# Int8 attention: the four pieces of side work of a block move one place later in TensorE's order, and two turns of the shares follow each other

## The chip, the cores and the metric

The kernel runs on one core of one Trainium2 chip. The metric is the device time of one execution in microseconds (us); of several runs the median is given. The engines are TensorE (PE in the rows, with its weight loads as PEld), VectorE (DVE), ScalarE (ACT), GpSimd (POOL) and SyncE (SP). Each works through its own list of instructions in program order, and the kernel orders them against each other by semaphores that it writes itself.

## The reference

The program is four pairs of an attention-like layer and a feed-forward layer on 8 blocks of 128 tokens with 256 channels. The change lies in the third attention, which quantises its query and output projections to 8 bits:

```python
def _L2_xattn_ref(x, cond, mask, wq, bq, wk, bk, wv, bv, wo, bo):
    NUM_HEADS = 16
    ...
    q = _w8a8_linear(x, wq, bq).reshape(B, N, H, D).transpose(0, 2, 1, 3)
    k = (cond @ wk.T + bk).reshape(B, L, H, D).transpose(0, 2, 1, 3)
    v = (cond @ wv.T + bv).reshape(B, L, H, D).transpose(0, 2, 1, 3)
    scores = jnp.einsum('bhnd,bhld->bhnl', q, k) * inv_sqrt_d + mask[:, None]
    attn = jax.nn.softmax(scores, axis=-1)
    o = jnp.einsum('bhnl,bhld->bhnd', attn, v)
    o = o.transpose(0, 2, 1, 3).reshape(B, N, C)
    return _w8a8_linear(o, wo, bo)
...
x = x + _L2_xattn_ref(_layernorm(x, axis=-1), ctx_2048, mask_BxSxS2_ff0, ...)
```

`_w8a8_linear` rounds each row of its input and each row of its weight to 127 steps of that row's largest magnitude. Here D, the width of a head, is 16, and the mask is one of 128 x 128 per block.

## The kernel before

The whole program is one launch of stages, each closed by a barrier of all engines. The stage of this attention is `int8_attention`; keys, values and the rounded weights were made earlier. It goes through the 8 blocks (b = 0 to 7), one list per engine, and these are its pieces:

- **TensorE**: `scores(b)` (L1493, 8 products of 32 rows, for all 16 heads), then four times `turn(b, i)` (L1503, which transposes the shares of four heads) and `values(b, i)` (L1514, four products of the turned shares with the values). Between them stands what is called the side work here: `turn_z` (L1475) and `make_q` (L1482), which make the query of block b + 2, and `turn_o` (L1525) and `output` (L1531), the output projection of block b - 1. All four write to one PSUM bank, `ps_m`, one after the other.
- **ScalarE**: `exponent(b, n)` (L1579, eight heads at a time), `pt_copy(b, i)` (L1586, which takes turned shares out of PSUM), and the copies that belong to the side work: `zT_copy` (L1565), `q_copy` (L1572) and `oT_copy` (L1590). `turn(b, 0)` needs `exponent(b, 0)`, `turn(b, 2)` needs `exponent(b, 1)`, and `values(b, i)` needs `pt_copy(b, i)`. There are two buffers of turned shares.
- **VectorE**: for each block the mask pass and the row maxima (`mask_and_top`, L1639 and L1645, two each), the sum of x and the output of block b - 2 with the statistics (`add_output`, L1667), the rounded z of block b + 2 (`rounded_z`, L1627 and L1617 to L1621) and the normalised, rounded output of block b - 1 (`normalise`).
- **GpSimd**: subtracts the maxima (L1451, two per block) and adds the output's bias to x.

So `output(b - 2)`, made by TensorE while it works on block b - 1, releases `add_output(b - 2)` on VectorE; behind it stand `rounded_z(b + 2)`, which `turn_z(b + 2)` waits for, `normalise(b - 1)` and the mask pass of block b + 1. That pass leads by the maxima, the subtraction and `exponent(b + 1, 0)` to `turn(b + 1, 0)`.

Of the kernel before, what the change touches and what calls it, by code (L numbers as in the profile page):

```python
# [25 lines left out]
B, S, D = 8, 128, 256  # L26
# [1379 lines left out]
def int8_attention(nc, g, a, w):  # L1406

    HG = 8
    with Stage(nc, "att2") as st:
# [21 lines left out]
        with nc.Block(no_gpsimd_drain=True) as block:  # L1431

            @block.sync
            def _(sp):
                sp.dma_start(mask[:, :, :], a.by_name["mask_ff"].rearrange("b q k -> q b k")).then_inc(mask_in, 16)
# [27 lines left out]
            def _(pe):  # L1463
                def turn_z(b):
                    pe.wait_ge(z_ready, b + 1)
                    if b == 1:
                        pe.wait_ge(qT_ready, 1)
                    elif b == 2:
                        pe.wait_ge(qT_ready, 2)
                    elif b == 3:  # L1470
                        pe.wait_ge(qT_ready, 3)
                    elif b > 3:
                        pe.wait_ge(x_done, b - 3)
                    for c in range(DC):
                        mm = nc.tensor.transpose(ps_m[:, c * P:(c + 1) * P], z[:, b % 2, c * P:(c + 1) * P], g.ident[:, :])  # L1475
                    mm.then_inc(z_turned, 1)

                def make_q(b):
                    pe.wait_ge(zT_ready, b + 1)
                    for n in range(DC):  # L1480
                        for c in range(DC):
                            mm = nc.tensor.matmul(ps_m[:, n * P:(n + 1) * P], g.wqT2[:, c, n * P:(n + 1) * P], zT[:, c, :],  # L1482
                                                  start=(c == 0), stop=(c == DC - 1))
                    mm.then_inc(q_made, 1)
# [54 lines left out]
                for b in range(B):  # L1539
                    if b + 1 < B:  # L1540
                        scores(b + 1)
                    turn(b, 0)
                    if b + 2 < B:
                        turn_z(b + 2)
                    turn(b, 1)
                    values(b, 0)
                    if b + 2 < B:
                        make_q(b + 2)
                    turn(b, 2)
                    values(b, 1)  # L1550
                    if b:
                        turn_o(b - 1)
                    turn(b, 3)
                    values(b, 2)
                    if b:
                        output(b - 1)
                    values(b, 3)
                turn_o(B - 1)
                output(B - 1)

            @block.scalar
            def _(act):
                def zT_copy(b):
                    act.wait_ge(z_turned, b + 1)
                    nc.scalar.copy(zT[:, :, :].rearrange("p c t -> p (c t)"), ps_m[:, 0:D]).then_inc(zT_ready, 1)  # L1565

                def q_copy(b):
                    act.wait_ge(q_made, b + 1)
                    if b >= 2:
                        act.wait_ge(s_ready, b - 1)  # L1570
                    for n in range(DC):
                        ins = nc.scalar.activation(qT[:, n, b % 2, :], ps_m[:, n * P:(n + 1) * P], ACT.Identity,  # L1572
                                                   bias=w.bq[:, n:n + 1])
                    ins.then_inc(qT_ready, 1)

                def exponent(b, n):
                    heads = slice(n * HG, (n + 1) * HG)
                    act.wait_ge(e_ready, 2 * b + n + 1)
                    nc.scalar.activation(e[:, b % 2, heads, :], e[:, b % 2, heads, :], ACT.Exp).then_inc(p_ready, 1)  # L1579

                def pt_copy(b, i):
                    t = 4 * b + i
                    act.wait_ge(pt_turned, t + 1)
                    if t >= 2:
                        act.wait_ge(pv_done, t - 1)
                    nc.scalar.copy(pt[:, t % 2, :], ps_t[:, t % 2, :]).then_inc(pt_ready, 1)  # L1586

                def oT_copy(b):
                    act.wait_ge(o_turned, b + 1)
                    nc.scalar.copy(oT[:, :, :].rearrange("p c t -> p (c t)"), ps_m[:, 0:D]).then_inc(oT_ready, 1)  # L1590

                zT_copy(0)
                q_copy(0)
                zT_copy(1)
                q_copy(1)
                for b in range(B):
                    exponent(b, 0)
                    pt_copy(b, 0)
                    if b + 2 < B:
                        zT_copy(b + 2)  # L1600
                    pt_copy(b, 1)
                    exponent(b, 1)
                    if b + 2 < B:
                        q_copy(b + 2)
                    pt_copy(b, 2)
                    if b:
                        oT_copy(b - 1)
                    pt_copy(b, 3)
                oT_copy(B - 1)

            @block.vector
# [1351 lines left out]
```

## Time and profile before

| what | value |
|---|---|
| device time, median of 3 runs | 1017.6 us (1013.01 to 1021.8) |
| profiled execution: its own time, its span | 1019.34 us, 1017.5 us |
| granted TensorE clock, mean over the span | 0.827 of full speed |
| busy share of the span: PE, DVE, ACT, POOL | 75%, 52%, 31%, 33% |
| this stage: TensorE's first instruction to VectorE's last | 410.68 to 515.29 us |

Times in the rows are microseconds from the span's start. A row of the timeline has the start, the duration, the engine, the line and the operation, out<-in with shapes, and in square brackets how long the engine was idle just before and which instruction released it.
### The profile page before, as it was taken

Reading aid. Unit: us, or ns where it says so; the run is one execution under the profiler, and the core shown is the slowest. Engines: PE = TensorE matmul, PEld = TensorE weight load, DVE = VectorE, ACT = ScalarE, POOL = GpSimd, SP = SyncE. Lnnn points to the kernel's source line nnn. Section 1 sums busy time; section 2 is a strip of 40 time slices with the busy share of each in tenths; the row PEclk is TensorE's granted clock in tenths of the full one; section 3 lists DMA queues with packets and bytes.
Section 4 is the critical chain, followed back from the end, with each engine's and each line's share of the span. In section 5 each row is a group of like instructions: output and inputs, shape, how many; then the busy total and the mean of one; then the engine's idle time right before and its main releaser. Section 6 shows DMA issues by size and latency. Waiting matters only on the chain. (4 is left out here: it accounts for less than half of the span.)

```text
span 1017.5 us, 12961 instructions
## 1 busy us (share of the span) xinstructions
PE 766.8 (75%) x4523; PEld 522.9 (51%) x4524; DVE 528.3 (52%) x1051; ACT 319.5 (31%) x524; POOL 336.4 (33%) x393
## 2 busy tenths in 40 slices
PE   3985647999997355789879899999808977687740
PEld 1432423777774123579854655555505544577730
DVE  3988674777755886787733111111352565753001
ACT  2002524555545343344512222222103643022220
POOL 2972130111106456334405500000260110566772
PEclk9996968999998565596959999999956986578775
DMA  9800000000000000000069211111110007237635
GB/s 333 284 36 0 1 1 1 1 2 1 1 1 1 0 1 0 21 2 1 1 235 377 69 36 39 40 41 42 52 53 1 2 17 227 68 109 196 153 53 147
DMA packets 54024, 67.24 MB, mean 66 GB/s; under 512 B 6802, under 2 KB 46738, under 8 KB 53970
## 3 DMA queue, kind: packets, MB, share of 16 engines
q1 hardware_dynamic: 44882, 53.80, 15.8%
q0 software_dynamic: 6656, 10.49, 5.0%
q10 hardware_dynamic: 2432, 2.23, 0.7%
q8 instruction: 34, 0.56, 0.2%
q14 instruction: 20, 0.16, 0.1%
HBM read 50.65 MB, written 15.86 MB: 65 GB/s over the span
## 5 line engine op out<-in xcount | busy, mean ns | idle before, releaser
L2096 PE MATMUL moe_ps_gu<-arena,moe_rowsT 128*128 x184 | 86.7, 615 | 5.9 <-issue 5.1
L2195 DVE TENSOR_TENSOR moe_h<-moe_silu,moe_ps_gu 128x512 f32<-128x512 f32 x23 | 15.8, 687 | 115.5 <-ACT moe_silu L2163 115.5
L1148 PE MATMUL att_ps_o<-v,att_pt 128*128 128x36 f32 x512 | 64.5, 275 | 3.8 <-ACT att_pt L1212 3.8
L2015 POOL DMA_INDIRECT moe_Z<-moe_y_slots,moe_slot x16 | 15.9, 992 | 154.8 <-DMA moe_y_slots<-moe_y 149.3
L133 POOL TENSOR_SCALAR var<-mv 128x1 f32<-128x1 f32 x56 | 13.1, 235 | 162.5 <-DVE mv L127 162.3
L1148 PEld LDWEIGHTS att_ps_o<-v,att_pt 128*128 128x128 f32 x512 | 62.2, 191 | 8.4 <-ACT att_pt L1212 7.6
L2096 PEld LDWEIGHTS moe_ps_gu<-arena,moe_rowsT 128*128 128x128 f32 x184 | 33.6, 192 | 45.4 <-issue 45.4
L2344 POOL DMA_INDIRECT moe_sum<-moe_y,moe_idx x32 | 47.1, 1473 | 22.0 <-DMA moe_sum<-moe_y,moe_idx 12.9
L1255 DVE TENSOR_REDUCE att_top<-att_ps_s 128x8 f32<-128x1024 f32 x32 | 39.0, 1219 | 27.8 <-PE att_ps_s L1125 27.8
L1212 ACT COPY att_pt<-att_ps_t 128x512 f32<-128x512 f32 x64 | 35.8, 586 | 54.3 <-PE att_ps_t L1137 54.3
L1080 POOL TENSOR_TENSOR att_kbd<-kT,head_of_four 128x512 f32<-128x512 f32 x16 | 16.7, 1047 | 99.4 <-PE att_ps_s L1125 98.3
L2334 POOL DMA_INDIRECT moe_rows<-moe_z_rows,moe_idx x32 | 38.6, 1206 | 24.3 <-DVE moe_idx L2535 15.4
L2105 PE MATMUL moe_ps_y<-arena,moe_hT 128*128 x184 | 43.6, 380 | 0.8 <-ACT moe_hT L2153 0.8
L2105 PEld LDWEIGHTS moe_ps_y<-arena,moe_hT 128*128 128x128 f32 x184 | 34.9, 190 | 15.1 <-issue 11.5
L1451 POOL TENSOR_TENSOR att_e<-att_e,att_top 128x1024 f32<-128x1024 f32 x16 | 30.1, 1904 | 36.3 <-DVE att_top L1645 36.3
L274 POOL TENSOR_TENSOR conv_kv<-zT,ctxT 128x512 f32<-128x512 f32 x32 | 37.1, 1208 | 8.4 <-ACT zT L369 8.3
L2425 PE MATMUL moe_ps_gu<-moe_rowsT,moe_gate_up 128*128 128x96 f32 x256 | 38.4, 322 | 1.9 <-issue 1.9
L1259 DVE TENSOR_TENSOR att_e<-att_ps_s,att_top 128x1024 f32<-128x1024 f32 x32 | 39.2, 1224 | 1.1
L2750 ACT ACTIVATE arena<-cos_ps_s 128x1024 f32<-128x1024 f32 x32 | 31.0, 1021 | 26.1 <-PE cos_ps_s L2707 26.1
L2425 PEld LDWEIGHTS moe_ps_gu<-moe_rowsT,moe_gate_up 128*128 128x128 f32 x256 | 37.8, 237 | 2.7 <-issue 2.4
L1204 ACT ACTIVATE att_e<-att_e 128x1024 f32<-128x1024 f32 x32 | 33.9, 1058 | 12.9 <-DVE att_e L1259 12.9
L1514 PEld LDWEIGHTS att_ps_o<-v,att_pt 128*128 128x128 f32 x256 | 36.1, 214 | 1.7 <-ACT att_pt L1586 1.0
(398 smaller groups left out, 1754.8 us busy)
## 6 DMA issues: line engine op xcount, KB each, us to landing
arena<-in_L_gate_up_dram SPq DMA_DIRECT2D x8, 1024.0 KB, 14.7
moe_gate_up<-in_L_gate_up_dram SPq DMA_DIRECT2D x16, 512.0 KB, 5.4
arena<-in_L_down_dram SPq DMA_DIRECT2D x8, 512.0 KB, 12.8
moe_down<-in_L_down_dram SPq DMA_DIRECT2D x8, 512.0 KB, 7.6
moe_rows<-moe_z_slots SPq DMA_DIRECT2D x23, 128.0 KB, 2.0
moe_y_slots<-moe_y SPq DMA_DIRECT2D x23, 128.0 KB, 1.7
moe_z_slots<-zeros SPq DMA_DIRECT2D x5, 512.0 KB, 6.3
conv_toep<-in_toeplitz_dram SPq DMA_DIRECT2D x8, 256.0 KB, 10.3
```

The costliest lines, as they stand in the source:

```text
L274: nc.gpsimd.tensor_tensor(kv[:, h % KV_SETS, c, :].rearrange("p (b j i) -> p b j i", b=B, j=CONV_I), rows_of(g.zT, c, h).unsqueeze(2).to_b ...
L1148: mm = nc.tensor.matmul(ps_o[:, h * 9:h * 9 + WIDE], pt[:, t % 2, r * P:(r + 1) * P], g.v1_flat[:, at:at + WIDE], start=True, stop=True)
L1204: nc.scalar.activation(e[:, q % 2, heads, :], e[:, q % 2, heads, :], ACT.Exp, scale=SCALE).then_inc(p_ready, 1)
L1212: nc.scalar.copy(pt[:, t % 2, :], ps_t[:, t % 2, :]).then_inc(pt_ready, 1)
L1255: nc.vector.tensor_reduce(top[:, k, heads], source, AX.X, ALU.max).then_inc(top_ready, 1)
L1259: nc.vector.tensor_tensor(e[:, k, heads, :], source, top[:, k, heads].unsqueeze(2).to_broadcast([P, 8, P]), ALU.subtract).then_inc(e_ready, 1)
L1514: mm = nc.tensor.matmul(ps_o[:, to:to + 34], pt[:, t % 2, r * P:(r + 1) * P], g.v2_flat[:, at:at + 34], start=True, stop=True)
L2096: mm = nc.tensor.matmul(ps_gu[:, k, which, :], rowsT[:, k, c, :], gate_up_at(e, c, which), start=(c == 0), stop=(c == DC - 1))
L2105: mm = nc.tensor.matmul(ps_y[:, k, 0:D], hT[:, k, m * P:(m + 1) * P], down_at(e, m), start=(m == 0), stop=(m == M - 1))
L2334: pool.indirect_dma_start(rows[:, n % RSLOTS, j, :], None, rows3.z, bass.IndirectOffsetOnAxis(idx[:, e:e + 1], 0)).then_inc(rows_in[n % RS ...
L2344: pool.indirect_dma_start(rows3.sums[e % 2], bass.IndirectOffsetOnAxis(idx[:, e:e + 1], 0), y[:, n % 2, j, :], None, compute_op=ALU.add).t ...
L2425: mm = nc.tensor.matmul(ps_gu[:, n % 2, which, j * C:(j + 1) * C], gate_up[:, n % WSLOTS, j, c, which * P:(which + 1) * P], rowsT[:, n % 2 ...
```

## The change

Only the order in which instructions are written changes, on two engines; no instruction is added or removed, and no wait is rewritten. On TensorE each of the four pieces of side work moves one place later: `turn_z` from behind turn 0 to behind value product 0, `make_q` from behind value product 0 to behind value product 1, `turn_o` from behind value product 1 to behind value product 2, and `output` from behind value product 2 to behind value product 3, the last of the block. Turns 0 and 1 then follow each other. On ScalarE the three copies that serve the side work move to match.

```diff
@@ TensorE
                     turn(b, 0)
-                    if b + 2 < B:
-                        turn_z(b + 2)
                     turn(b, 1)
                     values(b, 0)
                     if b + 2 < B:
-                        make_q(b + 2)
+                        turn_z(b + 2)
                     turn(b, 2)
                     values(b, 1)
-                    if b:
-                        turn_o(b - 1)
+                    if b + 2 < B:
+                        make_q(b + 2)
                     turn(b, 3)
                     values(b, 2)
                     if b:
+                        turn_o(b - 1)
+                    values(b, 3)
+                    if b:
                         output(b - 1)
-                    values(b, 3)
@@ ScalarE
                     pt_copy(b, 0)
-                    if b + 2 < B:
-                        zT_copy(b + 2)
                     pt_copy(b, 1)
                     exponent(b, 1)
                     if b + 2 < B:
+                        zT_copy(b + 2)
+                    pt_copy(b, 2)
+                    if b + 2 < B:
                         q_copy(b + 2)
-                    pt_copy(b, 2)
+                    pt_copy(b, 3)
                     if b:
                         oT_copy(b - 1)
-                    pt_copy(b, 3)
```

TensorE, one block in the middle of the stage (b = 1 to 5 read alike), from its first turn to its last value product, before:

```order
L1503 MATMUL att_ps_t<-ident,att_e 128x128 x4
L1475 MATMUL att_ps_m<-ident,att_z 128x128 x2
L1503 MATMUL att_ps_t<-ident,att_e 128x128 x4
L1514 MATMUL att_ps_o<-v,att_pt 128x34 x4
L1482 MATMUL att_ps_m<-att_zT,wqT 128x128 x4
L1503 MATMUL att_ps_t<-ident,att_e 128x128 x4
L1514 MATMUL att_ps_o<-v,att_pt 128x34 x4
L1525 MATMUL att_ps_m<-ident,att_o 128x128 x2
L1503 MATMUL att_ps_t<-ident,att_e 128x128 x4
L1514 MATMUL att_ps_o<-v,att_pt 128x34 x4
L1531 MATMUL att_ps_m<-woT,att_oT 128x256 x2
L1514 MATMUL att_ps_o<-v,att_pt 128x34 x4
```

The same block in the change, from its first two turns, merged into one row (x8), to the scores that open the next block:

```order
L1503 MATMUL att_ps_t<-ident,att_e 128x128 x8
L1514 MATMUL att_ps_o<-v,att_pt 128x34 x4
L1475 MATMUL att_ps_m<-ident,att_z 128x128 x2
L1503 MATMUL att_ps_t<-ident,att_e 128x128 x4
L1514 MATMUL att_ps_o<-v,att_pt 128x34 x4
L1482 MATMUL att_ps_m<-att_zT,wqT 128x128 x4
L1503 MATMUL att_ps_t<-ident,att_e 128x128 x4
L1514 MATMUL att_ps_o<-v,att_pt 128x34 x4
L1525 MATMUL att_ps_m<-ident,att_o 128x128 x2
L1514 MATMUL att_ps_o<-v,att_pt 128x34 x4
L1531 MATMUL att_ps_m<-woT,att_oT 128x256 x2
L1493 MATMUL att_ps_s<-kbd,att_qT 128x256 x8
```

`turn_z` (L1475) now stands behind two turns and a value product where one turn stood ahead of it, and `output` (L1531) changed places with the last value product, so that the scores of the block after next follow the output directly.

ScalarE, one block from its first exponent to its last copy of turned shares or of the output, before:

```order
L1579 ACTIVATE att_e<-att_e 128x1024
L1586 COPY att_pt<-att_ps_t 128x512
L1565 COPY att_zT<-att_ps_m 128x256
L1586 COPY att_pt<-att_ps_t 128x512
L1579 ACTIVATE att_e<-att_e 128x1024
L1572 ACTIVATE att_qT<-att_ps_m,L_bq 128x128 x2
L1586 COPY att_pt<-att_ps_t 128x512
L1590 COPY att_oT<-att_ps_m 128x256
L1586 COPY att_pt<-att_ps_t 128x512
```

and in the change:

```order
L1579 ACTIVATE att_e<-att_e 128x1024
L1586 COPY att_pt<-att_ps_t 128x512 x2
L1579 ACTIVATE att_e<-att_e 128x1024
L1565 COPY att_zT<-att_ps_m 128x256
L1586 COPY att_pt<-att_ps_t 128x512
L1572 ACTIVATE att_qT<-att_ps_m,L_bq 128x128 x2
L1586 COPY att_pt<-att_ps_t 128x512
L1590 COPY att_oT<-att_ps_m 128x256
```

The second exponent (L1579) now comes directly behind two copies of turned shares, ahead of the copy of z, and the copy of the output (L1590) is the block's last.

VectorE's, GpSimd's and SyncE's lists stay as they are.

## Rows read from the trace of the kernel before

**Rows 1.** --lines, whole run: TensorE's turn of z; busy us, mean ns | idle, releaser.

```profile
L1475 PE MATMUL att_ps_m<-ident,att_z 128*128 128x128 f32 x16 | 4.8, 394 | 9.4 <-DVE att_z L1621 9.4
```

**Rows 2.** --timeline, TensorE, blocks 5 to 6; start us, us, what [idle before <-releaser].

```profile
482.62 0.66 PE L1503 MATMUL att_ps_t<-ident,att_e 128*128 128x128 f32 x4
484.06 0.44 PE L1475 MATMUL att_ps_m<-ident,att_z 128*128 128x128 f32 x2 [0.79 <-DVE att_z L1621]
...
485.73 1.14 PE L1482 MATMUL att_ps_m<-att_zT,wqT 128*128 128x128 f32 x8
486.70 0.60 PE L1503 MATMUL att_ps_t<-ident,att_e 128*128 128x128 f32 x4
...
489.45 1.11 PE L1531 MATMUL att_ps_m<-woT,att_oT 128*128 128x256 f32 x4
490.40 0.98 PE L1514 MATMUL att_ps_o<-v,att_pt 128*128 128x34 f32 x8
491.30 1.15 PE L1493 MATMUL att_ps_s<-kbd,att_qT 32*128 32x256 f32 x16
492.83 1.09 PE L1503 MATMUL att_ps_t<-ident,att_e 128*128 128x128 f32 x8 [0.38 <-ACT att_e L1579]
494.16 1.08 PE L1514 MATMUL att_ps_o<-v,att_pt 128*128 128x34 f32 x8 [0.24 <-ACT att_pt L1586]
495.60 0.66 PE L1503 MATMUL att_ps_t<-ident,att_e 128*128 128x128 f32 x4 [0.37 <-ACT att_e L1579]
```

**Rows 3.** --timeline, VectorE, blocks 2 to 7: mask passes, sums, z.

```profile
436.01 2.35 DVE L1639 SCALAR_TENSOR_TENSOR att_e<-att_ps_s,att_mask 128x1024 f32<-128x1024 f32 x2
...
443.26 0.42 DVE L1667 TENSOR_TENSOR X<-X,att_ps_m 128x256 f32<-128x256 f32 x1 [2.65 <-PE att_ps_m L1531]
...
448.49 2.35 DVE L1639 SCALAR_TENSOR_TENSOR att_e<-att_ps_s,att_mask 128x1024 f32<-128x1024 f32 x2
...
453.01 0.41 DVE L1667 TENSOR_TENSOR X<-X,att_ps_m 128x256 f32<-128x256 f32 x1
...
454.02 1.93 DVE L1627 TENSOR_SCALAR att_z<-X,mv,rstd 128x256 f32<-128x256 f32 x1
...
459.79 2.35 DVE L1639 SCALAR_TENSOR_TENSOR att_e<-att_ps_s,att_mask 128x1024 f32<-128x1024 f32 x2
...
474.93 2.35 DVE L1639 SCALAR_TENSOR_TENSOR att_e<-att_ps_s,att_mask 128x1024 f32<-128x1024 f32 x2
...
481.92 0.46 DVE L1627 TENSOR_SCALAR att_z<-X,mv,rstd 128x256 f32<-128x256 f32 x1
...
486.23 2.35 DVE L1639 SCALAR_TENSOR_TENSOR att_e<-att_ps_s,att_mask 128x1024 f32<-128x1024 f32 x2
...
494.03 2.35 DVE L1639 SCALAR_TENSOR_TENSOR att_e<-att_ps_s,att_mask 128x1024 f32<-128x1024 f32 x2
...
507.43 0.42 DVE L1667 TENSOR_TENSOR X<-X,att_ps_m 128x256 f32<-128x256 f32 x1 [4.41 <-PE att_ps_m L1531]
```

**Rows 4.** --timeline, GpSimd: both subtractions of block 3.

```profile
452.05 3.75 POOL L1451 TENSOR_TENSOR att_e<-att_e,att_top 128x1024 f32<-128x1024 f32 x2 [4.97 <-DVE att_top L1645]
```

**Rows 5.** --timeline, TensorE, blocks 2 to 4: first turns and the turn of z.

```profile
444.97 0.66 PE L1503 MATMUL att_ps_t<-ident,att_e 128*128 128x128 f32 x4
...
455.09 0.66 PE L1503 MATMUL att_ps_t<-ident,att_e 128*128 128x128 f32 x4 [0.37 <-ACT att_e L1579]
457.62 0.55 PE L1475 MATMUL att_ps_m<-ident,att_z 128*128 128x128 f32 x2 [1.88 <-DVE att_z L1621]
...
473.09 1.11 PE L1503 MATMUL att_ps_t<-ident,att_e 128*128 128x128 f32 x4
```

**Rows 6.** --windows: stretch, us, busy us of each engine, TensorE's granted clock.

```profile
433.00:434.00 1.00, 1.00 (x14) 0.95 (x17) 0.27 (x2) 0.48 (x1) 0.37 (x1) 0.96 0.00 0
...
457.00:458.00 1.00, 0.38 (x3) 0.38 (x4) 0.93 (x5) 0.00 (x0) 0.35 (x1) 0.91 0.00 0
...
474.00:475.00 1.00, 1.00 (x7) 1.00 (x7) 0.90 (x5) 0.76 (x2) 0.36 (x1) 0.56 0.07 16
```

## The prediction

> **What bounds the kernel now.** The stages are closed by barriers, so what this one gains or loses the program gains or loses; I therefore read only its lists. First the groups by line: TensorE stands idle 9.4 us in all before the turn of z, until VectorE has written z [rows 1]. That is the wait the change goes for. Then TensorE's timeline at the full clock. From the first turn of block 5 at 482.62 to that of block 6 at 492.83 are 10.21 us, with two waits: 0.79 for z, and 0.38 for the next exponent [rows 2]. Without them TensorE would need 9.04.
>
> VectorE's and GpSimd's timelines show what stands behind both waits. A mask pass starts at 448.49, GpSimd's subtractions 3.56 later at 452.05, and they hold it until 455.80, 3.75 later [rows 3, 4]. The first operation of z has started at 454.02, behind a sum that had not waited (453.01), and takes 1.93 us, to 455.95; the same one takes 0.46 at 481.92, where the subtractions are nearly done [rows 3]. So z gets through only behind the subtractions, and from their end to the next mask pass at 459.79 it is another 3.99. Together 3.56 + 3.75 + 3.99 = 11.30 us, and the next undisturbed pair, 474.93 to 486.23, is 11.30 again [rows 3]. **This loop is longer than TensorE's own 9.04.** The first turn of a block that waits for its exponent starts 6.60 us after the mask pass: 448.49 to 455.09, and 486.23 to 492.83 [rows 2, 3, 5].
>
> Last the clock. It is full until about 457.8 (the slice from 457 has 0.91), half until about 474.9 (0.56 in the slice from 474), and full in the blocks behind; it also fell at about 433.9 [rows 6]. Ahead of the fall at 457.8 TensorE had waited 0.37, run one turn, and waited 1.88 for z [rows 5]. The block it fell in took 18.00 us from first turn to first turn (455.09 to 473.09) [rows 5], or 16.12 without the wait. That one block is the dearest thing in the stage.
>
> **The change, part by part.** No instruction is added, and no DMA is issued from these lists but the mask's, which stays where it is. VectorE's and GpSimd's lists are untouched, so the loop of 11.30 stays.
>
> *Turn of z behind a value product.* z comes to TensorE later, so the 0.79 goes. In its place two turns run straight into the value product, which needs the first copy of shares. Blocks 6 and 7, which have no z to turn, show just that: 492.83 to 494.16 with 0.24 of wait, and the third turn at 495.60 with 0.37, 2.77 us from first to third turn [rows 2]. The turn of z fits into the 0.37. From the third turn to the scores of block 5 are 4.60 (486.70 to 491.30), to which the query product adds 0.97 (485.73 to 486.70); the scores take 1.15 [rows 2]. An undelayed block at the full clock then needs 2.77 + 4.60 + 0.97 + 1.15 = 9.49, which is 0.72 less than the 10.21 now and 0.45 more than 9.04. At half clock two turns outlast the copy, so the short waits lie between nothing and their 0.61; I take none there.
>
> *What is late next.* 9.49 is still under 11.30. The time that TensorE no longer waits for z it waits for the exponent of the next block, at the first turn. At the full clock this part is worth nothing.
>
> *Output behind the last value product.* VectorE's sum waits for it, and z, the normalising and the next mask pass are queued behind that sum. The product that goes ahead takes 0.90 (490.40 to 491.30) [rows 2]. Where VectorE waits already, as before 443.26 (2.65), it and all behind it come 0.90 later; where it doesn't, as at 453.01, nothing happens until the loop's slack is used up [rows 3]. At the stage's end there is no cover: the last normalising stands behind the sum of block 6, which waited 4.41 for its output until 507.43 [rows 3]. The change adds **0.90** there.
>
> *Query product and turn of the output later.* The query has until the scores of the next block but one, more than a block; the normalised output is ready earlier than its turn asks for it. Their cover is the rest of the block; without it they would cost their own length, 0.97 for the query. I cost them at nothing. The copies on ScalarE move with them and keep to the order in which TensorE fills the bank.
>
> **The sum, against the profiled execution.** Blocks 0 and 1 I leave as they are. The output of block 0 comes 0.90 later, so the mask pass of 448.49 starts at 449.39 and the turn of 455.09 at 455.99. TensorE has been ready since 444.97 + 9.49 = 454.46, so it now waits 1.53 there. I let the clock fall in this block as it does now. It then takes 16.12 without the 1.88, and with a few tenths for the exponent and the first copy 16.4: the next first turn is at 472.4 instead of 473.09, 0.7 earlier. The output at the end of this slow block comes later by a value product at half clock, an estimated 1.6 (0.90 x 16.12 / 9.04), so VectorE goes on 1.6 - 0.7 = 0.9 later, and with the loop at 11.30 this stays so to block 7, whose mask pass moves from 494.03 to 494.9. With the 0.90 at the end the sum is **+1.8 us**.
>
> The profiled execution took 1019.34 us, 1.74 more than the median of the runs shown; 1019.34 + 1.8 - 1.74 = **1019.4 us** for the median.
>
> Bounds of what I left alone, blocks 0 and 1: if the clock comes up one block later there, it costs 16.12 - 9.49 = 6.6; if it does not fall at 434, at most what the loop leaves is won, 448.49 - 436.01 - 11.30 = 1.2 [rows 3].
>
> **The rivals.** *The clock holds* (0.25). With the wait for z gone no wait of 1.88 stands behind a single turn, and the fall at 457.8 does not come. Then mask passes follow at the loop's 11.30 from 449.39 on: 460.7, 472.0, 483.3, and for the last, where no z is made, 7.80 later (486.23 to 494.03 now) at 491.1. That is 2.9 earlier than 494.03; less 0.90 at the end -2.0, and 1015.6 for the median, 1014.4 with the 1.2. Against it: TensorE must idle 11.30 - 9.49 = 1.8 before each first turn.
>
> *Slower, by the clock at that very place* (0.20). The wait for z, once divided between two places, is collected in front of the first turn, 1.5 to 1.8 us in each of blocks 3 to 6. Each time the clock falls there, the block takes 16.4 instead of 11.30, 5.1 more. One fall more than now gives +1.8 + 5.1, 1024.5; it decides from the second on, at 1029.6. For it speaks the fall behind 0.37 and 1.88 of waiting; against it that more work than one turn now stands behind the wait, and that after a slow block TensorE is late and does not wait at all.
>
> *The turns do not hold the clock* (0.05). With two turns in a row behind a wait, transposes alone follow it. If they counted as idleness, every block from the second on would run at half clock: five blocks of 16.12 from 444.97 put the last first turn at 525.6 instead of 500.63 (492.83 and 7.80), about +25, 1042. The Trainium skill, TensorE: Matmul & The Clock Gate, Part 4, says of PE-mode transposes that they do not count as busy in the same way and that the full clock does not engage for them. By that rule the two turns are the worst thing to put behind a wait; the trace speaks against so hard a reading, since the clock rose at 474.9 when turns and the scores were what TensorE had been running, and had fallen at 433.9.
>
> *That the order does not take effect* can be left out: TensorE's and ScalarE's lists differ as the diff says. The last 0.05 is for what I don't see.
>
> **How the numbers follow.** The forecast, one fall as now, has 0.45, or 0.50 with the unseen; 1019.4 is its time. The range reaches from the clock that holds, 1014.4, less 3 of the 4 us by which the runs of one kernel lie on either side of their middle, to one more fall, 1024.5, with 2 us for blocks 0 and 1: 1011 to 1026.5. One per cent, about what a measurement of this kernel can tell, is 10 us. Faster by that is beyond what the loop leaves (0.03); slower takes two falls more, a quarter of the slower rival, or the turns (0.05 + 0.05 = 0.10); the rest, 0.87, is within.
>
> **What would show it.** Right: the wait for z is nearly gone, the idle time before the first turns (released by the exponent) has grown to 1.5 to 1.8 us at the full clock, undisturbed mask passes still follow at 11.3, value products 0 wait about 0.24, and the stage's end has 0.9 more between the last value product and the last sum. Wrong: mask passes closer than 11.3 in blocks with z, a first turn that doesn't wait at the full clock, or a granted clock in this stage that differs by more than one block's worth. A time under 1011 would mean that the clock gains here, or in a later stage, more than the loop allows.

## The result, and the profile after

The changed kernel takes **1031.6 us** (median of 4 runs, 1029.96 to 1031.92) against 1017.7, a ratio of 1.015 with a 95% interval of 1.010 to 1.020. It is slower by 14 us; 1019.4 was forecast, with 1011 to 1026.5 as the range and 0.10 for slower by over 1%. A second set gave 1031.8 against 1017.6 (e5 below). The medians below are of all runs; the ratios leave out runs more than 1.5% above the fastest of their kernel.

The profiled execution took 1031.89 us, 12.55 more than that of before. From the stage's first z (410.35) to its last operation on VectorE (534.67) are 124.3 us instead of 106.7, so the stage lost 17.6. The stages behind it were 6.8 us shorter in this execution, and it began 1.8 later; both differ between executions of one kernel too (in e5's profile, of the same kernel, the stage began 0.9 earlier and what follows it was 3.9 shorter). Inside the stage, by first turns: blocks 0 and 1 took 31.2 us (425.22 to 456.44) instead of 21.5, blocks 2 to 6 took 62.7 (to 519.15) instead of 55.7, and the end 15.5 instead of 14.7.

TensorE's groups by line (busy us, mean ns | idle us before, and who ended it), answering [rows 1]:

```profile
L1514 PE MATMUL att_ps_o<-v,att_pt 128*128 128x34 f32 x256 | 43.0, 324 | 6.6 <-DVE att_o L1654 5.7 <-ACT att_pt L1586 0.9
...
L1475 PE MATMUL att_ps_m<-ident,att_z 128*128 128x128 f32 x16 | 4.8, 398 | 5.8 <-DVE att_z L1621 5.8
```

The wait for z is 5.8 instead of 9.4, all of it the stage's very first (5.84). Before, 5.85 of the 9.4 was that first wait too, which no order in the blocks can touch; the change could go only for the other 3.6, and those are gone. But the value products now wait 6.6 us, 5.7 of it for **L1654 on VectorE**, a releaser that is in no row of before. The first value product of a block has to wait until VectorE has read the last block's products out of the one PSUM bank that holds them (`o_read` in `values`). TensorE's timeline shows where, answering [rows 2, 5]:

```profile
466.43 1.09 PE L1503 MATMUL att_ps_t<-ident,att_e 128*128 128x128 f32 x8
469.74 1.05 PE L1514 MATMUL att_ps_o<-v,att_pt 128*128 128x34 f32 x8 [2.22 <-DVE att_o L1654]
470.63 0.62 PE L1475 MATMUL att_ps_m<-ident,att_z 128*128 128x128 f32 x2
...
483.76 1.36 PE L1503 MATMUL att_ps_t<-ident,att_e 128*128 128x128 f32 x8
485.77 1.05 PE L1514 MATMUL att_ps_o<-v,att_pt 128*128 128x34 f32 x8 [0.65 <-DVE att_o L1654]
...
493.76 1.09 PE L1503 MATMUL att_ps_t<-ident,att_e 128*128 128x128 f32 x8
497.07 1.05 PE L1514 MATMUL att_ps_o<-v,att_pt 128*128 128x34 f32 x8 [2.22 <-DVE att_o L1654]
```

At 469.74 and 497.07 TensorE has run its two turns, with no wait ahead of them, and then stands 2.22 us; in the block between, 485.77, it stands 0.65. The turn of z comes only behind that. VectorE's timeline of the same block, answering [rows 3], shows why the bank is read so late:

```profile
459.83 2.35 DVE L1639 SCALAR_TENSOR_TENSOR att_e<-att_ps_s,att_mask 128x1024 f32<-128x1024 f32 x2
...
465.34 0.42 DVE L1667 TENSOR_TENSOR X<-X,att_ps_m 128x256 f32<-128x256 f32 x1 [0.91 <-PE att_ps_m L1531]
...
466.36 0.93 DVE L1627 TENSOR_SCALAR att_z<-X,mv,rstd 128x256 f32<-128x256 f32 x1
...
468.56 0.35 DVE L1621 TENSOR_SCALAR att_z<-att_z,att_front_s 128x256 f32<-128x256 f32 x1
468.82 0.25 DVE L1652 RECIPROCAL att_rec<-att_ps_o 128x16 f32<-128x16 f32 x1
469.11 0.49 DVE L1654 TENSOR_TENSOR att_o<-att_ps_o,att_rec 128x128 f32<-128x128 f32 x2
...
471.13 2.35 DVE L1639 SCALAR_TENSOR_TENSOR att_e<-att_ps_s,att_mask 128x1024 f32<-128x1024 f32 x2
...
487.16 2.35 DVE L1639 SCALAR_TENSOR_TENSOR att_e<-att_ps_s,att_mask 128x1024 f32<-128x1024 f32 x2
...
498.46 2.35 DVE L1639 SCALAR_TENSOR_TENSOR att_e<-att_ps_s,att_mask 128x1024 f32<-128x1024 f32 x2
```

The sum at 465.34, the z that starts at 466.36 and is done at 468.9, and only then the reciprocal (468.82) and the multiplications (469.11) that read the bank. Before the change the first value product stood behind the turn of z, which waited for z, and the 0.8 us from z to the end of the multiplications were in part covered by the second turn. Mask passes still follow at 11.30 where nothing disturbs them: 459.83 to 471.13, 487.16 to 498.46.

The clock, by stretches (busy us of each engine, then TensorE's granted clock), answering [rows 6]:

```profile
445.00:446.00 1.00, 1.00 (x7) 1.00 (x6) 0.00 (x0) 0.40 (x1) 1.00 (x2) 0.50 0.00 0
457.00:458.00 1.00, 0.81 (x7) 0.57 (x5) 0.93 (x4) 0.59 (x2) 0.31 (x1) 0.97 0.00 0
465.00:470.00 5.00, 2.66 (x29) 1.87 (x27) 4.34 (x13) 3.09 (x4) 3.07 (x5) 1.00 0.01 2
470.00:471.00 1.00, 1.00 (x10) 1.00 (x10) 0.86 (x5) 0.00 (x0) 0.55 (x1) 0.85 0.00 0
471.00:480.00 9.00, 9.00 (x45) 9.00 (x44) 4.74 (x5) 3.50 (x7) 3.75 (x2) 0.50 0.00 1
```

Blocks 0 and 1 ran at half clock throughout, until 457.0, where before it had been full from about 430 on but for 434 to 437. It was full from 457 to 470.7 and fell 1 us behind the end of the wait of 2.22; the rest of the block went at half (17.3 us from first turn to first turn), and the same again behind 497.07 (17.4). Before, one block of this stretch did that.

### The profile page after: what moved, and what is told of

It is laid out like the page before. It is cut to its first block and busy times, and to the rows that moved or that the text cites. A ratio compares the mean times of both kernels' runs of the same rounds, so it can differ in the third digit from the quotient of the medians.

```text
span 1030.1 us, 12961 instructions
## 1 busy us (share of the span) xinstructions
PE 776.9 (75%) x4523; PEld 530.0 (51%) x4524; DVE 529.0 (51%) x1051; ACT 319.4 (31%) x524; POOL 335.5 (33%) x393
## 5 line engine op out<-in xcount | busy, mean ns | idle before, releaser
L1148 PEld LDWEIGHTS att_ps_o<-v,att_pt 128*128 128x128 f32 x512 | 62.6, 192 | 8.1 <-ACT att_pt L1212 7.4
L1080 POOL TENSOR_TENSOR att_kbd<-kT,head_of_four 128x512 f32<-128x512 f32 x16 | 16.7, 1046 | 99.8 <-PE att_ps_s L1125 98.8
L1514 PE MATMUL att_ps_o<-v,att_pt 128*128 128x34 f32 x256 | 43.0, 324 | 6.6 <-DVE att_o L1654 5.7
L1514 PEld LDWEIGHTS att_ps_o<-v,att_pt 128*128 128x128 f32 x256 | 42.9, 253 | 8.4 <-issue 4.9
L2750 ACT ACTIVATE arena<-cos_ps_s 128x1024 f32<-128x1024 f32 x32 | 31.0, 1021 | 24.5 <-PE cos_ps_s L2707 24.5
L1137 PE MATMUL att_ps_t<-ident,att_e 128*128 128x128 f32 x256 | 37.6, 281 | 0.0
## 6 DMA issues: line engine op xcount, KB each, us to landing
arena<-in_L_gate_up_dram SPq DMA_DIRECT2D x8, 1024.0 KB, 14.7
```

The source lines that it names most:

```text
L1137: mm = nc.tensor.transpose(ps_t[:, t % 2, r * P:(r + 1) * P], e[:, q % 2, 4 * i + r, :], g.ident[:, :])
L1148: mm = nc.tensor.matmul(ps_o[:, h * 9:h * 9 + WIDE], pt[:, t % 2, r * P:(r + 1) * P], g.v1_flat[:, at:at + WIDE], start=True, stop=True)
L1514: mm = nc.tensor.matmul(ps_o[:, to:to + 34], pt[:, t % 2, r * P:(r + 1) * P], g.v2_flat[:, at:at + 34], start=True, stop=True)
```

## The experiments

Times are medians, ratios are to the kernel before on the same chip with their 95% intervals. The stage's length is that of the one profiled execution, from the stage's first z to the first operation of the next stage on VectorE.

| kernel | us | ratio | stage, us |
|---|---|---|---|
| before | 1017.7 | | 108.7 |
| changed | 1031.6 | 1.015 (1.010 to 1.020) | 126.3 |
| e1 changed, bank read early | 1018.0 | 1.001 (0.998 to 1.004) | 108.5 |
| e2 changed, work in the wait | 1024.1 | 1.007 (1.002 to 1.011) | 112.2 |
| e3 before, output moved alone | 1018.6 | 1.001 (0.998 to 1.004) | 116.5 |
| e4 changed from block 2 on | 1018.4 | 1.001 (0.999 to 1.004) | 114.0 |
| e5 changed, again | 1031.8 | 1.016 (1.011 to 1.021) | 123.5 |
| e6 changed in blocks 0, 1 alone | 1021.2 | 1.004 (1.000 to 1.008) | 120.1 |
| e7 before, bank read early | 1027.9 | none (1016 to 1037) | 113.6 |
| e8 before, normalising ahead of z | 1044.5 | 1.027 (1.021 to 1.033) | 139.9 |
| e9 changed, products at the start | 1017.9 | 1.000 (0.995 to 1.006) | 112.2 |
| e10 = e1 + e9 | 1007.3 | 0.992 (0.988 to 0.996) | 102.1 |
| e11 = e10, products before first turns | 1005.3 | 0.988 (0.978 to 0.998) | 104.1 |
| e12 before, two turns in a row alone | 1018.5 | 1.001 (0.997 to 1.005) | 110.5 |
| e13 before, products at the start | 1021.7 | 1.002 (0.998 to 1.006) | 112.0 |
| e14 changed from block 1 on | 1020.0 | 1.003 (0.999 to 1.008) | 120.7 |
| e15 = e11, last bank read early | 1009.6 | 0.993 (0.988 to 0.998) | 100.1 |

**e1: the wait for the bank taken away.** On VectorE the operations that read the bank (`read_o`: the reciprocal, the two multiplications and the signal `o_read`) go ahead of the sum and of z; `round_o` is the rest of `normalise`:

```diff
...
                     mask_and_top(b)
+                    if b:
+                        read_o(b - 1)
                     if b >= 2:
                         add_output(b - 2)
                     if b + 2 < B:
                         rounded_z(b + 2)
                     if b:
-                        normalise(b - 1)
+                        round_o(b - 1)
...
```

> The changed kernel, with VectorE's list altered: the part of the normalising that reads the PSUM bank of value products (reciprocal and the two multiplications) goes ahead of the sum and of z, so the first value product of a block no longer waits behind z. Theory (the wait for the bank): the 4 waits of the first value product for VectorE, 5.7 us in all, fall under 0.5, the clock does not fall behind them, block 5 comes back from 17.35 to about 10 us, and the time falls from 1031.6 to between 1017 and 1025 (upper end if the 9.7 us that blocks 0 and 1 lost have another cause). Rival (the output behind the last value product makes VectorE late, whatever the first value product waits for): 1029 to 1033.

1018.0 us: 13.6 of the 14 us are back. In its profile no value product waits for VectorE. TensorE's and then VectorE's timeline:

```profile
459.01 1.09 PE L1503 MATMUL att_ps_t<-ident,att_e 128*128 128x128 f32 x8 [0.92 <-ACT att_e L1579]
460.34 1.08 PE L1514 MATMUL att_ps_o<-v,att_pt 128*128 128x34 f32 x8 [0.24 <-ACT att_pt L1586]
461.55 0.44 PE L1475 MATMUL att_ps_m<-ident,att_z 128*128 128x128 f32 x2
...
469.53 1.09 PE L1503 MATMUL att_ps_t<-ident,att_e 128*128 128x128 f32 x8 [0.96 <-ACT att_e L1579]
```

```profile
452.42 2.35 DVE L1639 SCALAR_TENSOR_TENSOR att_e<-att_ps_s,att_mask 128x1024 f32<-128x1024 f32 x2
...
456.94 0.25 DVE L1652 RECIPROCAL att_rec<-att_ps_o 128x16 f32<-128x16 f32 x1
457.22 0.49 DVE L1654 TENSOR_TENSOR att_o<-att_ps_o,att_rec 128x128 f32<-128x128 f32 x2
457.62 0.41 DVE L1669 TENSOR_TENSOR X<-X,att_ps_m 128x256 f32<-128x256 f32 x1
...
458.63 1.24 DVE L1627 TENSOR_SCALAR att_z<-X,mv,rstd 128x256 f32<-128x256 f32 x1
...
462.94 1.22 DVE L1639 SCALAR_TENSOR_TENSOR att_e<-att_ps_s,att_mask 128x1024 f32<-128x1024 f32 x1
```

What is left are waits of 0.92 and 0.96 for the exponent at the first turn and 0.24 for the first copy of shares, the ones that the prediction had named, and the clock stayed full from 436 to 501. The reading operations at 456.94 and 457.22 run while GpSimd still subtracts, so VectorE's loop is 10.52 (452.42 to 462.94) instead of 11.30. Both gains come with one edit, and e1 alone doesn't separate them; e7 puts the same edit on the kernel before. Nor is all of the gain the edit's by its profile: blocks 2 to 6 took 49.8 us instead of 62.7, but blocks 0 and 1 also took 22.2 instead of 31.2, with the clock rising at 436 in block 0, up to which TensorE's rows are those of the changed kernel. The changed kernel was not run in the set of e1 to e4, so a difference between chips or executions is not excluded there.

**e2: the wait filled with work.** Eight products of the query's shape (16 records) into the bank of side work, behind the second turn of blocks 2 to 5; the turn of z writes over them.

```diff
                     turn(b, 1)
+                    if 2 <= b < B - 2:
+                        pe.wait_ge(x_done, b - 1)
+                        for _ in range(2):
+                            for n in range(DC):
+                                for c in range(DC):
+                                    nc.tensor.matmul(ps_m[:, n * P:(n + 1) * P], g.wqT2[:, c, n * P:(n + 1) * P],
+                                                     zT[:, c, :], start=(c == 0), stop=(c == DC - 1))
```

> The changed kernel, with 8 products of the query's shape (their result is overwritten) put behind the second turn of blocks 2 to 5, where TensorE waits for the bank of value products; they add about 1.95 us of TensorE work per block at the full clock, 3.9 at half. Theory that the loss runs through the clock: with TensorE busy in the wait the clock stays full in blocks 3 and 5 and the time falls to 1022 to 1028 in spite of the added work. Rival (the length of the waits costs, not the clock): the clock falls as before, and the added work makes it 1033 to 1042.

1024.1, 7.5 us under the changed kernel with more work in it. TensorE's timeline of one block:

```profile
458.32 1.95 PE L1549 MATMUL att_ps_m<-att_zT,wqT 128*128 128x128 f32 x16
460.71 1.05 PE L1514 MATMUL att_ps_o<-v,att_pt 128*128 128x34 f32 x8 [0.43 <-DVE att_o L1661]
```

The bank is still read late; TensorE is only busy until 0.43 before that. The clock was full from 435 to 503 and the mask passes followed at 11.3. Blocks 2 to 6, of which 2 to 5 hold the added work, took 53.6 us instead of 62.7: there a wait filled with products that nobody needs is cheaper than an idle one, and the loss runs through the clock. Here too blocks 0 and 1, which the edit leaves alone, took 22.0 instead of 31.2; e4 to e6 and e14 go into that.

**e3 and e12: the parts alone, on the kernel before.** e3 moves `output(b - 1)` behind `values(b, 3)`; e12 moves `turn(b, 1)` ahead of `turn_z(b + 2)` and the copy of z behind `pt_copy(b, 1)`.

> The kernel before, with one part of the change alone: the output product goes behind the block's last value product. Theory (the wait for the bank): the turn of z still stands between the first turn and the first value product, which then does not wait for the bank; the time stays within 1015 to 1023 (0.9 more at the stage's end). Rival (VectorE's late sum is the cause): most of the loss is here, 1026 to 1032.

> The kernel before with the second turn ahead of the turn of z, nothing else moved: two turns in a row, then z, then the first value product, with the copy of z behind the second copy of shares. Theory (the bank): TensorE waits 1.5 us or so for z behind two turns and then about 0.5 for the bank, the gap is split by the turn of z; 1017 to 1026. Rival (two turns in a row let the clock fall, whatever waits): 1029 or more.

Neither costs anything in the median (1.001 both). In e3's single profile z comes later against the first turn (waits of 1.52, 1.52 and 1.88, where 0.70, 1.88 and 0.79 were) and the stage is 7.8 us longer, so that the move is not free in every execution. In e12 the two waits come one after the other, with the turn of z between them:

```profile
458.55 0.44 PE L1475 MATMUL att_ps_m<-ident,att_z 128*128 128x128 f32 x2 [1.44 <-DVE att_z L1621]
459.33 1.28 PE L1514 MATMUL att_ps_o<-v,att_pt 128*128 128x34 f32 x8 [0.34 <-DVE att_o L1654]
```

1.44 for z and 0.34 for the bank, behind two turns in a row. The rival that two turns in a row let the clock fall, whatever waits, put e12 at 1029 or more and is refuted; in e1, too, two turns stand behind a wait of 0.92 to 0.96 in four blocks, and the clock held.

**e4, e14 and e6: the changed order in some of the blocks.** Both loops test b: the order before below the bound and the changed one from it on (e4: 2, e14: 1), or the reverse (e6: changed in blocks 0 and 1).

```diff
                 for b in range(B):
+                    if b < 2:
...
+                    else:
```

> The order before in blocks 0 and 1, the changed order from block 2 on (both lists). Theory of two separate losses: blocks 0 and 1 take about 21.5 us again instead of 31.2, the waits for the bank stay in blocks 2 to 5, one block more runs at half clock, and the time is 1021 to 1026. Rival (the waits for the bank are the whole loss, the long blocks 0 and 1 follow from nothing in the order): as the changed kernel, 1029 to 1032.

> The changed order from block 1 on, the order before in block 0 alone, where nothing waits for the bank yet. If the loss at the start comes from block 0 (its query product stands later, behind a value product, and the clock is not lifted by it): as with the order before in blocks 0 and 1, 1016 to 1021. If it comes from block 1: 1027 to 1032.

> The changed order in blocks 0 and 1 alone, the order before from block 2 on. Theory A (the order of the first two blocks keeps the clock at half): 1026 to 1029. Theory B (a draw): 1016 to 1021, as the kernel before, with no wait of a first value product for the bank.

e4 1018.4, e14 1020.0, e6 1021.2. e4 came out under both its theories (1021 to 1026, and 1029 to 1032): its waits for the bank are there (1.26, 1.86, 1.90), but they cost next to nothing in the median. In e6 the clock stayed at half until 456.4 and blocks 0 and 1 took 31.2 us again, yet the median lost 3.6 us, not 9.7, between the ranges of its theories; seven of its ten runs took 1017 to 1025 and three 1034 to 1039. In single profiles the stages do add up: e6 11.4 us over before, e4 5.3, together 16.7, and the changed kernel 17.6. In the medians of the program they do not: 3.6 and 0.2, against 14.

The profiles do show which block makes the loss at the start. In e14, with the order before in block 0 and the changed one from block 1 on, blocks 0 and 1 took 21.1 us:

```profile
424.93 1.12 PE L1503 MATMUL att_ps_t<-ident,att_e 128*128 128x128 f32 x4 [0.79 <-ACT att_e L1599]
...
446.05 1.09 PE L1503 MATMUL att_ps_t<-ident,att_e 128*128 128x128 f32 x8
```

```profile
432.00:433.00 1.00, 1.00 (x8) 1.00 (x7) 0.90 (x4) 0.59 (x1) 1.00 (x1) 0.57 0.00 0
```

Its clock rose at 432.9, 7.9 us behind the first turn of block 0. In the seven profiles in which block 0's query product stands behind value product 0 (before, e3, e4, e7, e8, e12, e14; no added products) the clock rose 6.7 to 8.0 us behind the start of that turn; in the five with the changed order in block 0 it rose 10.1 (e2), 10.2 (e1), 24.4 (e5), 31.8 (the changed kernel) and 31.9 us (e6) behind it. So in these profiles the loss at the start comes from the order of block 0, and not from that of block 1; e14's long stage (120.7) comes from its blocks 2 to 6 (64.4 us, with waits for the bank of 1.87, 2.22 and 1.86). By how much the rise is late differs between executions with the same list of block 0, and whether the turn of z or the query product, both later there, delays it was not tried.

**e5: the changed kernel again.**

> The changed kernel itself, unaltered, in more runs and with another profile. Two experiments with the same order in blocks 0 and 1 had the clock full from 437 and 435 us on, where the changed kernel's profile had it at half until 457, 9.7 us lost. Theory A (the order makes it): all runs at 1029 to 1033, and blocks 0 and 1 take 31 us again. Theory B (at what point of the work the clock rises differs from run to run): a spread, some runs at 1018 to 1025, and the waits for the bank of 0.65 and 2.22 us in blocks 2 to 5 wherever the clock is full.

The six runs spread from 1024.3 to 1036.5, so what the clock does differs from run to run (theory B), but around a middle that is as high as before. In this profile the clock rose earlier, at 448.7, and the waits for the bank were 1.86, 1.86, 2.22 and 1.86, with a fall behind three of the four.

**e9 and e13: products at the start.** Two products of 128x256 into a free bank, between the query product of block 1 and the loop, where TensorE waits 0.7 and 0.8 us.

```diff
+                def extra(b, count):
...
+                    for _ in range(count):
+                        nc.tensor.matmul(ps_t[:, 0, 0:D], g.woT2[:, 0, 0:P], g.woT2[:, 1, :], start=True, stop=True)
...
                 make_q(1)
+                extra(0, 2)
                 for b in range(B):
```

> The changed kernel with two added products of 128x256 between the second query product and the scores of block 1, ahead of the loop, where TensorE waits 0.71 and 0.79 us; nobody reads their result (a bank of turned shares that is still free). They take about 1.9 us at half clock, about 0.4 of it on the path. Theory (blocks 0 and 1 lose by the clock, since nothing in their order lifts it): the clock is full before or in block 0, blocks 0 and 1 take 20 to 26 us instead of 28 to 31, and the time is 1021 to 1028, the waits for the bank remaining. Rival (the loss at the start is no matter of the clock): 1031 to 1034.

> The kernel before with the two added products at the start. If the change's loss at the start is its own (the order of blocks 0 and 1 keeps the clock at half where the order before does not), the kernel before has little to win there: 1014 to 1019. If the start is a loss that both kernels have, and the change's own loss is the wait for the bank: 1004 to 1011, about 10 to 14 us under the kernel before, as the added products brought the changed kernel 13.9.

On the changed kernel they bring 13.8 us, more than forecast (1021 to 1028). Its profile, TensorE's waits for the bank and the clock by stretches:

```profile
444.50 1.05 PE L1514 MATMUL att_ps_o<-v,att_pt 128*128 128x34 f32 x8 [2.16 <-DVE att_o L1661]
...
455.79 1.05 PE L1514 MATMUL att_ps_o<-v,att_pt 128*128 128x34 f32 x8 [2.22 <-DVE att_o L1661]
```

```profile
425.00:435.00 10.00, 9.51 (x87) 8.38 (x87) 9.62 (x19) 6.48 (x12) 4.88 (x4) 1.00 0.01 2
...
445.00:455.00 10.00, 8.45 (x77) 7.41 (x76) 8.76 (x17) 5.32 (x10) 3.75 (x2) 1.00 0.01 2
455.00:465.00 10.00, 9.21 (x53) 9.24 (x53) 6.57 (x12) 3.70 (x8) 5.23 (x5) 0.63 0.00 1
```

The clock is full from 421 on, blocks 0 and 1 take 18.0 us (423.26 to 441.24), and in blocks 2 to 5 it fell once, behind the wait at 455.79; those at 444.50 and, in block 5, of 2.22 at 482.25 it outlasted. So a wait of 2.2 us lets the clock fall in some cases, not in all. On the kernel before the same products bring nothing (1.002; 1021.7 is over both ranges of that forecast). In its profile the clock is full early too, from 419, and blocks 0 and 1 take 17.9 us instead of 21.5, but it falls twice at the end of a wait of 1.88 for z, at 442 and 480, where the kernel before had one such fall. With an early full clock each kernel is left with its own waits.

**e7 and e8: VectorE's order altered in the kernel before.** e7 is e1's edit; e8 puts the maximum and the small operations ahead of the sum as well, and the rounding of the output ahead of z; at the stage's end it reads the last bank ahead of the sum of block 6.

> The kernel before with VectorE's early read of the bank of value products (reciprocal and multiplications ahead of the sum and z), as in the first experiment. There the loop of mask passes fell from 11.3 to 10.5 us, since those three operations now run while GpSimd's subtractions keep z waiting. If the loop bounds the kernel before: 10.5 per block again, z about 0.8 earlier against the first turn than now (waits of 1.1 instead of 1.9), fewer falls of the clock, 1009 to 1016. If TensorE's order bounds it: 1017 to 1020.

> The kernel before with still more of the normalising under GpSimd's subtractions: reciprocal, multiplications, maximum and the two small operations ahead of the sum, the rounding itself behind it and ahead of z. VectorE's work per block is then back to back: loop 10.1 us. Theory (loop): 1008 to 1015. Rival (z now stands behind the rounding and TensorE waits for it behind its first turn, which lets the clock fall): 1018 to 1026.

Both expectations failed, and both medians lie above their rivals' ranges too: 1027.9 (four runs: 1016, 1020, 1036, 1037, no interval) and 1044.5. In e7 TensorE waits 2.13 us for z behind the single first turn in each of blocks 2 to 5. In e8, where z also stands behind the rounding, TensorE's waits and the clock by stretches are:

```profile
453.13 0.44 PE L1475 MATMUL att_ps_m<-ident,att_z 128*128 128x128 f32 x2 [3.76 <-DVE att_z L1621]
...
471.45 0.69 PE L1475 MATMUL att_ps_m<-ident,att_z 128*128 128x128 f32 x2 [2.35 <-DVE att_z L1621]
```

```profile
445.00:455.00 10.00, 6.24 (x55) 5.51 (x53) 6.80 (x19) 3.57 (x7) 0.73 (x1) 0.95 0.00 0
455.00:465.00 10.00, 10.00 (x46) 9.64 (x45) 2.59 (x3) 3.71 (x7) 3.75 (x2) 0.50 0.01 2
465.00:475.00 10.00, 7.65 (x42) 6.37 (x43) 8.47 (x21) 2.50 (x4) 1.62 (x4) 0.50 0.00 1
```

3.76 us idle behind the first turn, then half clock for 24 us, 2.35 in the next block, and so on by turns: blocks of 14 to 15 between ones of 19. VectorE's shorter loop brought nothing here, where TensorE is made to wait in one piece. Read with e1, the profiles show the difference: with the bank read early, TensorE waits 2.13 for z in each of four blocks under the order before, and 0.9 for the exponent, never for z, under the changed one, where two turns and a value product stand in front of the turn of z. That the changed order is then the faster one is likely (1018.0 against 1027.9), but e7's four runs are too far apart to show it.

**e10, e11 and e15: what follows from it.** e10 is e1 with the products at the start; e11 adds two such products ahead of the first turn of blocks 3 to 7, into the free bank of turned shares; e15 reads the bank early in the last block too.

> The first experiment (changed order, early read of the bank) with the two added products at the start. If the theory of both losses holds, the clock is full from block 0 on and stays so until block 6 or 7, with blocks at 10.5 us: 1011 to 1017, faster than the kernel before by up to 6 us. Rival (the start costs what the added products take, and the clock falls as often): 1018 to 1022.

> As the last, and with two added products ahead of the first turn of blocks 3 to 7, into the free bank, where TensorE waits 0.96 us for the exponent at the full clock (they take about 0.95). Theory: the clock no longer falls in blocks 6 and 7, the stage's end is 5 us shorter where it fell before, the time 1008 to 1015. Rival (the added work stands on the path): 1017 to 1022.

> The eleventh experiment with VectorE's last early read ahead of the sum of block 6 as well, which takes the bank's reading, 0.75 us, off the stage's end. Expected 0.5 to 1 us under the eleventh, 1003 to 1009. If the early read there delays the sum and the output more than it brings: as the eleventh or 1 us over.

1007.3, 1005.3 and 1009.6: all three beat both kernels, by 0.7 to 1.2% against the kernel before. e10 and e11 came out under their forecasts (1011 to 1017, 1008 to 1015). e15 and e11 overlap in their intervals, and the expected 0.5 to 1 us between them is not to be told. e15's clock:

```profile
425.00:435.00 10.00, 9.41 (x86) 8.25 (x85) 8.00 (x17) 6.63 (x12) 4.89 (x5) 1.00 0.01 2
...
485.00:495.00 10.00, 9.16 (x73) 8.31 (x71) 8.44 (x18) 6.12 (x10) 6.59 (x9) 1.00 0.00 0
```

It is full from 421 to 503, blocks 2 to 5 follow at 10.5 us, and the stage is 100.1 us, 8.6 less than before. Against the changed kernel, e1 brings 13.6, e9 13.8 and both together 24.4, nearly the sum.

## Why the prediction was wrong, point by point

**The step that failed** is "Turn of z behind a value product", with its "what is late next". It priced the first value product's wait by blocks 6 and 7 (0.24, for the copy of shares), which make no z: there VectorE reads the bank directly behind the sum, long before TensorE asks. In blocks 2 to 5 z stands in between. The wait for the bank was in the code of `values`, and no row of before shows it, because the turn of z covered it. The sentence should have been: the value product that goes ahead of z waits for an operation that stands *behind* z on VectorE; z's wait of 1.88 [rows 5] grows by the 0.78 between what z and what the multiplications release (458.55 to 459.33 in e12) and shrinks by the second turn (1.09 for two, 0.65 for one). 1.88 + 0.78 - 0.44 is the measured 2.22. The idle time was expected at the next first turn, 1.5 to 1.8 us; there the turns' whole wait fell from 2.6 to 1.6 us. The prediction also read the whole 9.4 us of [rows 1] as the wait that the change goes for; 5.85 of it is the stage's first.

**The clock** was forecast to fall once from block 2 on, as before; in this profile it fell twice. The rival "slower, by the clock at that very place" had the price about right: a slow block and the next take 17.3 + 10.0, two blocks at the loop 22.6, so 4.7 a fall where 5.1 stood. Over the kernel before, whose last blocks were shorter than the loop (10.21 and 7.80), the one fall more made blocks 2 to 6 longer by 7.1. The rival had the place wrong: behind the second turn, not in front of the first. By it one fall more gave 1024.5; the rest of the way to 1031.6 is not in it.

**Blocks 0 and 1** were left as they are, with 6.6 us as the upper bound; they lost 9.7. The bound was one block at half clock; both were. That term was mis-sized. It is the order of block 0 that keeps the clock down (e14, and the rises in twelve profiles), and with the clock lifted early the loss is gone (e9: 18.0 us for both blocks). What in that order does it, and why the rise came after 10 us in two profiles and after 24 to 32 in three, stays open.

**How much of the 14 us is which** is open too. Either remedy alone brings the median back: the early read (e1) or the products at the start (e9). With the changed order in one part of the blocks alone the medians lose 0.2 (e4) and 3.6 (e6).

**Right** were the wait for z (gone), the loop (11.30, and the same in e2), and the end of the stage, 0.86 longer where 0.90 was forecast. The turn of z in the shadow of the third turn's wait is not to be seen in the changed kernel, where the bank delays both, but in e1: 2.81 us from first to third turn (459.01 to 461.82) where 2.77 was forecast. The output's move costs the median nothing when it is made alone (e3).

**The rule of the Trainium skill on transposes** (TensorE: Matmul & The Clock Gate, Part 4), by which the full clock does not engage for them, got 0.05. The runs speak against it here: two turns in a row alone gave 1.001 (e12), and in e1 they stood behind a wait of 0.9 us in four blocks at the full clock.

## To carry to other kernels

When an instruction is moved ahead of another on an in-order engine, list every wait that it makes itself and ask where on the *other* engine's list the releaser stands: a wait that never shows in the profile may be covered by the very one that is taken away. Idle time of TensorE has a price beyond its length if the clock falls behind it. A block with waits of 1.44 and 0.34 took 12.5 us (e12, 456.02 to 468.50), one with 2.22 in one piece 17.3; that is one pair, not a rule. Idle time filled with unneeded products was cheaper than idle time left empty on the changed kernel (e2, e9), and no cheaper on the kernel before (e13). A reader of a shared buffer that frees it for another engine belongs ahead of work that nobody is waiting for yet (e1), but not ahead of work that is waited for (e7).

## What the runs showed of the hardware

- VectorE's first operation on z waits for GpSimd's subtractions, the three that read PSUM do not: in e1, under subtractions from 455.97 to 459.72, the reciprocal and the multiplications at 456.94 and 457.22 take 0.25 and 0.49 us for two, as in the changed kernel with GpSimd idle (0.26 and 0.49 at 437.82 and 438.11), while the z at 458.63 takes 1.24, against 0.38 with GpSimd idle (482.94 of the changed kernel). The Trainium skill, SBUF — State Buffer, section Who interferes with whom, says that a VectorE `tensor_scalar` in a 2-port mode and a GpSimd operation exclude each other for the whole instruction, and that one with at most one SBUF input outside these modes doesn't contend; these rows agree, though none shows the mode of an instruction.
- The same wait does not always have the same effect on the clock: behind 2.16, 2.22 and 2.22 us in e9 it held, fell and held; behind 0.9 in e1's blocks 3 to 6 it held, behind 3.76 in e8 it fell.
- TensorE can run long without idle time at half clock: in the changed kernel from 425.22 to 457.0, with no gap. In e2, with the same order in blocks 0 and 1, the full clock came 10.1 us behind the first turn.
- The medians of the program and the single profiles of one stage disagree by several us (e6, e14). From the first operation of the next stage on VectorE to the end of the span the profiled executions took 489 to 502 us (e6 488.9, e1 501.6; before 500.3, changed 493.5), in kernels that do not differ there. What makes it was not tried.
